# A graph network of four blocks: the first layer's target rows fetched in a stage of their own, the edge lists read straight from the inputs, and two prefetches of target rows by GpSimd

**Profiler page.** One profiled execution on the slowest core, in us unless ns is written; L12 is line 12 of the kernel. 1 busy time (PEld: TensorE's weight loads), 2 busy tenths in 40 slices (PEclk: granted clock), 3 DMA queues, 4 the chain that ended last, 5 costly groups with the idle time before them and its releaser, 6 DMA issues. The chain is left out here.

```text
span 5784.8 us, 105438 instructions
## 1 busy us (share of the span) xinstructions
PE 4497.3 (78%) x24851; PEld 3351.3 (58%) x24851; DVE 3664.0 (63%) x13925; ACT 2760.9 (48%) x6045; POOL 3556.8 (61%) x3609
## 2 busy tenths in 40 slices
PE   2897946669998998635767746999999898776774
PEld 1575734447786687534655534666666685443774
DVE  4897845546775787744358737899999403443652
ACT  0497945543783585533211100888888422222431
POOL 0477767740660471075767750888888675777687
PEclk9998967779999999955989879999999757888887
DMA  3365656659888887844677769888898434443564
GB/s 107 118 217 165 202 173 207 209 170 317 271 276 267 280 289 260 281 150 154 231 219 157 141 117 265 274 283 284 283 285 284 139 116 146 142 147 114 133 117 64
DMA packets 726797, 1164.91 MB, mean 201 GB/s; under 512 B 104781, under 2 KB 387647, under 8 KB 726270
## 3 DMA queue, kind: packets, MB, share of 16 engines
q1 hardware_dynamic: 556220, 936.12, 50.0%
q0 software_dynamic: 134400, 161.92, 13.7%
q10 hardware_dynamic: 36000, 64.94, 3.0%
HBM read 638.98 MB, written 545.66 MB: 205 GB/s over the span
## 5 line engine op out<-in xcount | busy, mean ns | idle before, releaser
L1080 POOL DMA_INDIRECT G_V<-layer_rows,i_tb x400 | 379.9, 950 | 576.7 <-POOLq L257 431.1
L1104 PE MATMUL bank<-first_last_indicators,G_V 125*128 (+1 forms) x1600 | 267.4, 289 | 180.5 <-DVE G_V L1739 180.5
L2521 POOL TENSOR_TENSOR P_gA<-P_x,bn_scale 128x512 f32<-128x512 f32 x196 | 250.8, 1280 | 227.1 <-DMA P_x<-node_table 203.1
L1912 POOL DMA_INDIRECT node_table<-H_out,H_rows_of_src x200 | 326.1, 1631 | 101.8 <-issue 55.5
L1912 POOL DMA_INDIRECT out<-O_out,i_srcf x200 | 320.7, 1603 | 101.6 <-issue 55.7
L1080 POOL DMA_INDIRECT G_x<-node_table,i_src x200 | 192.8, 964 | 306.4 <-POOLq L257 245.7
L1104 PEld LDWEIGHTS bank<-first_last_indicators,G_V 125*128 125x128 f32 x1600 | 271.3, 256 | 184.6 <-issue 129.9
L2602 ACT ACTIVATE P_xh<-P_xh,P_nb,P_rs 128x128 f32<-128x128 f32 x784 | 320.2, 479 | 0.0
L1444 PE MATMUL bank<-B_S,B_V 127*128 127x125 f32 x2000 | 279.6, 285 | 47.5 <-DVE B_S L1420 37.8
L1008 POOL DMA_INDIRECT degree_and_position<-es_posf,es_i_position x200 | 197.2, 986 | 179.2 <-DMA dst_keys<-dst_keys 118.6
L1444 PEld LDWEIGHTS bank<-B_S,B_V 127*128 127x128 f32 x2000 | 255.6, 199 | 59.3 <-issue 49.1
(11 more groups left out here) (465 smaller groups left out, 14184.3 us busy)
## 6 DMA issues: line engine op xcount, KB each, us to landing
P_x<-node_table SPq DMA_DIRECT2D x196, 512.0 KB
x_and_h<-P_xh SPq DMA_DIRECT2D x195, 512.0 KB
B_V<-values SPq DMA_DIRECT2D x250, 256.0 KB, 2.7
BN_g<-node_table SPq DMA_DIRECT2D x195, 256.0 KB
out<-P_out SPq DMA_DIRECT2D x195, 256.0 KB
node_table<-G_xg SPq DMA_DIRECT2D x97, 512.0 KB
values<-G_V SPq DMA_DIRECT2D x150, 256.0 KB
layer_rows<-A_a SPq DMA_DIRECT2D x100, 256.0 KB, 3.3
```

What stands on the lines that cost most here:

```text
L1080: pool.indirect_dma_start(out=rows[u][:, c, :], out_offset=None, in_=table, in_offset=index_of(index, i, c)).then_inc(landed[u], 16)
L1104: last = nc.tensor.matmul(m.bank[7][:, bass.ds((i * TILE + c) * 2, 2)], V[0:EP, c, :], m.ind[0:EP, bass.ds(i * TILE + c, 1), :].rearrange( ...
L1912: pool.indirect_dma_start(out=table, out_offset=index_of(index, i, c), in_=out[u][:, c, :], in_offset=None, bounds_check=table.shape[0] - ...
L2521: nc.gpsimd.tensor_tensor(t[v % 2][:], x[v][:, :, D:2 * D], m.Arow[:].unsqueeze(1).to_broadcast([128, TILE, D]), ALU.mult)\
```

**Timings so far.**

| what | us |
|---|---|
| median of 3 runs | 5776.05 (5771.94 to 5776.87) |
| the profiled execution | 5786.49, span 5784.8 |
| weights, order and setup | 0 to 203.5 |
| positions, lookup | 203.5 to 738.5 |
| A, A_shared | 738.5 to 1277.0 to 1289.4 |
| B1 | 1289.4 to 1461.5 |
| G1 to P3 | 1461.5 to 4544.8 |
| G4, G4_shared | 4544.8 to 4810.4 to 4822.5 |
| B5 | 4822.5 to 5362.4 |
| leaving | 5362.4 to 5784.8 |

**Computes.**

```
def sage_mean(h, Wn, Ws, b):                    # block 1, three of these
    return h @ Ws.T + b + (segment_sum(h[src], dst) * inv_deg) @ Wn.T
block1: sage_mean three times, relu after the first and the second
block2: h = (mean_by_dst(h[src] - e) @ WO.T + bO + mean_by_src(h[dst] - e) @ WI.T + bI
             + h @ WS.T + bS) / 3, then batch norm over the nodes
block3: m = segment_sum(h[src] @ Wmsg.T + bmsg + embed[type], dst);  gru_cell(m, h)
block4: t = h @ W.T + b;  mean over the edges of each src of t[dst], 0 where there are none
```

**Patch.**

- **Weights.** `load_weights` becomes a class. Its loads are issued by ACT in the first block of `order_edges`; PE turns the matrices and ACT copies them in the block of `edges_setup`; POOL does the splitting there. One block less.
- **Lists.** SP loads the edge lists from the inputs, in the first block of `order_edges`, ahead of the copies of `edge_attr`, which move to the second block ahead of the `If`. If `dst` were unsorted, the lists would be loaded again.
- **Histogram.** It takes its sources from an own load (any order of edges gives the same counts) and stands in the block of the index tables: groups 0 to 7 between the chain's steps, the other 42 behind it, in banks 6 and 7.
- **Layer 1's targets.** A no longer gathers `x[dst]`, normalises, transposes or stores it. A new stage function `first_layer` takes the place of `layer(.., 1, ..)`: it gathers the target rows (8 slots), stores them, normalises them on DVE and ACT, transposes them on PE, and does layer 1. POOL fetches 4 of the 50 groups at the end of its work in A and 2 in A_shared. The keys have one bank instead of two.
- **Edge GRU.** POOL fetches 2 groups of target rows at the end of its work in G4 and 2 in G4_shared; B5 gathers the rest.

The core of the diff:

```
+class RowsAhead:
+    def fetch(self, pool, groups):
+        for g in range(self.fetched, self.fetched + groups):
+            gather(pool, None, self.index, g, g % self.count, self.table, self.whole, self.landed)
+        self.fetched += groups
 def edges_start(nc, m, a, targets):            # stage A, GpSimd
                 def body(i, u, f):
                     f.after(s_h, i - 4)
-                    f.landed(s_xo, i - 4, u)
-                    gather(pool, f, m.i_src, i, u, a["x"], xs_whole, s_gs)
-                    gather(pool, f, m.i_dst, i, u, a["x"], xd_whole, s_gd)
+                    gather(pool, f, m.i_src, i, u, a["x"], xs_whole, s_g)
                 every(pool, n, body)
+                targets.fetch(pool, 4)
...
+def first_layer(nc, m, a, targets):            # stage B1, VectorE
+                    if has(i):
+                        f.landed(s_g, i, w, 64)
+                        ln.stats(dve, f, i, u, [xd[w][:, c, :] for c in range(TILE)])
+                    if has(i - 1):
+                        ln.finish(f, i - 1, (u - 1) % 4)
+                        row_selectors(nc, m, f, i - 1, (u - 1) % 4, bK, S, s_row, s_sel, s_agg)
+                    if has(i - 4):
+                        f.after(s_T, i - 4)
+                        f.landed(s_ro, i - 8, u)
+                        nc.vector.tensor_copy(rows[u][:], bR[u % 2][0:EP, :]...).then_inc(s_r, 1)
...                                             # stage B1, TensorE
+                    key_row(nc, m, f, i, bK, s_row, s_sel, behind=1)
+                    if has(i - 2):             # transposes of the targets to bH, then
+                        add_up(nc, m, f, i - 2, v, V, S, bA[v % 2], s_V, s_sel, s_agg)
+                    if has(i - 4):             # back to rows, bR, then s_T
+                    if has(i - 3):
+                        nc.tensor.matmul(bM[v % 2][:, 0:EG], m.w["self1"], hdT[v][:], start=True, stop=False)
+                        nc.tensor.matmul(bM[v % 2][:, 0:EG], m.w["neigh1"], agg[v][:], start=False, stop=True)
...
-def key_row(nc, m, f, i, bank, s_row, s_sel):
+def key_row(nc, m, f, i, bank, s_row, s_sel, behind=2):
-        f.after(s_sel, i - 2)
+        f.after(s_sel, i - behind)
...
 def messages(nc, m, a, targets):               # stage G4, GpSimd
                 every(pool, n, body)
+                targets.fetch(pool, 2)
-    share_segments(nc, m, "G4_shared")
+    share_segments(nc, m, "G4_shared", gpsimd=lambda pool: targets.fetch(pool, 2))
 def gru(nc, m, a, targets):                    # stage B5, GpSimd
-                    if f.has(i + 2):
+                    if f.has(i + 2) and i + 2 >= targets.fetched:
                         f.after(s["fin"], i - 6)
-                        f.after(s["T"], i - 2)
...
 def edges_setup(nc, m, a, weights, lists):     # VectorE; TensorE has the same groups
+            early(0, 1)
             dve.wait_ge(s_t, 4)
...
+            early(2, 3, 4)
             dve.wait_ge(s_t, 6)
...
+            early(5, 6, 7)
             dve.wait_ge(s_t, 7)
...
+            sweep(dve, EARLY, n, n - 1, count, back=EARLY - 1, ahead=0, special=0)
```

More of the change, by code:

```diff
@@ L604, in _ @@
                 sp.dma_start(b[:], a["dst"][SPAN - 1:SPAN - 1 + (EP - 1) * SPAN].rearrange("(p t) -> p t", t=SPAN)[:, 0:2]).then_inc(s_d, 16)
[L605 to L611 removed]
+                lists.sources(sp, a)
+                sp.wait_ge(lists.s_prev, 1)
+                lists.load(sp, a)
+            @block.scalar
+            def _(act):
+                weights.load(act)
+            @block.gpsimd
+            def _(pool):
+                nc.gpsimd.memset(lists.rows[3][0][0:1, :], -1).then_inc(lists.s_prev, 1)
+                weights.constants(pool)
             @block.vector
@@ L625, in _ @@
             def _(pe):
+                pe.wait_ge(weights.s_ms, 6)
                 pe.wait_ge(s_v, 3)
@@ L658, in _ @@
                         sp.dma_start(ea[:], a["edge_attr_128"].rearrange("(p t) f -> p t f", t=T)[:, bass.ds(i * TILE, TILE), :]).then_inc(s_e, 16)
+                    lists.landed(sp)
+                    sp.wait_ge(s_o, n * 256)
+                    lists.load(sp, m.edge)
+                    lists.landed(sp, times=2)
             @block.vector
@@ L760, in sb @@
         return keep.enter_context(nc.sbuf_tensor("es_" + name, shape, dt))
-    ri = [[sb(f"r_{k}{c}", [TC, EP], I32) for c in range(2)] for k in ("dst", "src", "typ", "prev")]
+    ri = lists.rows
     rf = [[sb(f"f_{k}{c}", [TC, EP]) for c in range(2)] for k in ("dst", "src", "typ", "prev")]
@@ L851, in _ @@
             dve.wait_ge(s_pad, 8)
-            dve.wait_ge(s_ld, 16 * 9)
+            dve.wait_ge(s_any, 4)
+            dve.wait_ge(s_16, 2)
+            lists.landed(dve)
             for k in range(4):
@@ L1062, in edges_setup, with __init__, every @@
     keep.close()
-def every(pool, n, body):
-    for i in range(n):
+    lists.stack.close()
+    weights.early.close()
+class RowsAhead:
+    def __init__(self, nc, m, name, index, table, width, count):
+        self.stack = ExitStack()
+        self.index, self.table, self.count, self.fetched = index, table, count, 0
+        self.whole = [self.stack.enter_context(nc.sbuf_tensor(f"{name}_{k}", [128, TILE, width], F32)) for k in range(count)]
+        self.landed = m.sems(name + "_landed", count)
+    def fetch(self, pool, groups):
+        for g in range(self.fetched, self.fetched + groups):
+            gather(pool, None, self.index, g, g % self.count, self.table, self.whole, self.landed)
+        self.fetched += groups
+def every(pool, n, body, first=0):
+    for i in range(first, n):
         body(i, i % 4, Flow(pool, lambda g: 0 <= g < n))
@@ L2310, in gru @@
     with Phase(m, "B5") as P:
-        x_whole = P.slots("x", [128, TILE, 2 * D], count=8)
-        x = [t[0:np_] for t in x_whole]
+        x = [t[0:np_] for t in targets.whole]
         out_whole = P.slots("out", [128, TILE, D])
```

622 lines of the change are left out of this document (375 added, 247 removed).

**Predicted.** The prediction took A and B5 as bound by POOL, B1 by PE. Its terms, -220 + 166 - 55 + 17.4 - 4.5 = -96, took the profiled 5786.5 to 5690, forecast 5680 by the median; range 5612 to 5765.

**Effect.** Faster: a run takes 2.6% less time than it did.

The changed kernel takes 5624.5 us (median of 4 runs, 5614.9 to 5625.0) against 5774.0 before: a ratio of 0.9737, interval 0.9724 to 0.975, 149.5 us less. The forecast was 5680; the time lies in its range, near the fast end, and the sign and the main steps held, but the gain was 1.6 times the one worked out. The profiled execution took 5624.5, its span 5622.7.

The account below looks back on a forecast made before the run.

Parts of the forecast that it names:

- The loop between PE and ScalarE: In A, PE's next product waits for ScalarE's copies; claimed to bind at 5.10 us a group at the high clock level.
- s = 0.2: In A and B1, the assumed share of time at PE's low clock level; gives 5.68 and 6.45 us a group.
- the 40 around the loop: In A, time outside the 49 group turns: 40 us, taken from 49.5 before.
- The ring: In B1, PE's keys, VectorE's selector, PE's turning back and VectorE's copy wait on each other: 6.05 us a turn at high clock.
- the two hand-overs: In B1's turn, two crossings between engines, claimed to cost 0.43 us.
- the term for chain and early groups: In the setup, VectorE's chain with eight histogram groups: 40 us of work and waits, 6 hidden, so 34.
- Drains: In G4, A_shared and G4_shared, prefetching makes stages wait for GpSimd's queue to empty: +5.5, +6.1 and +5.8, together +17.4 us.
- B5, -4.5 said: In B5, groups fetched ahead gain only at the start, where PE waited 3.63 us for rows: -4.5 us.
- The low clock: Rival for A and B1: waits keep PE at the lower clock level; up to +96 us, 5872; chance 0.13.
- the break-even of 0.70: In A and B1, the granted clock from which point on the whole change loses.
- That the ring doesn't bind: Rival for B1: it runs at GpSimd's pace, 266 us, 72 less, kernel 5608; chance 0.10.
- The third rival: Rival for the setup: weight loads or edge_attr copies hold things back, chain some 35 us later, kernel 5715; chance 0.08.

Follow-up runs that it names:

- the second of before: The kernel before, without any edit, profiled once more: 5772.4 us.

**Why the prediction was right, and where it was too small.**

**A, -220 said, about -246 measured (-248.5 between the two profiles, -243.8 to the second of before).** The loop between PE and ScalarE binds as said: 5.10 us at the high level was the figure, 5.09 the turn. The term that was mis-sized is the share of time at the low level. I took s = 0.2, so 5.68 a turn; in the loop (730 to 960) the clock is 1.00, and the stretch's 0.92 comes from what lies in front of the loop and behind it. 49 x 5.09 + 40 = 289 is nearly the measured 289.9, so the 40 around the loop held too. One of the signs to look for failed: POOL was said to be idle in A, and in the loop it issues almost without a pause.

**B1, +166 said, +155.7 measured.** The ring is there, and two edits that open it in different places take B1 to 245 and 252. Its size at the high level was 5.66 us, not 6.05. In the turn from 1010.97 TensorE's part is 2.14 us (1.99 said), VectorE's 3.42 (3.63 said), and the two hand-overs are 0.10 together (0.43 said). The mean of the last 45 turns is 6.51 (1005.32 to 1298.49), against 6.45: more turns than one in five were partly at the low level, and from 1100 on the turns at the full clock, too, take 6.0 to 6.1 us; what makes these longer than 5.66 is not shown. The two errors cancel, and that the turn came out right is luck. What is left, 10 us, is the first turns, three of them at 2.7 to 3.4 us, while the ring was not closed.

**Setup, -55 said, -49.5 measured at its end.** Start of the chain 31.7 said, 32.59 seen. The loop of 42 was put at 65.7 and came at 69.55: the term for chain and early groups, 34 us, was 37, because GpSimd's work beside it slows VectorE's tiles, which I had not seen (moving that work away gave 3.2 back). Behind it the 42 groups took 1.4 us more than the 74.7 said (69.55 to 145.62).

**Drains, +17.4 said, +8.1 measured.** For G4 5.5 was said and 6.1 came. In the two shared stages I used G4's 7.95 us of drain; behind only eight gathers it is 2.2, so the stages grew by 0.8 and 1.2 where 5.8 and 6.1 were said. The drain of one stage was carried to another without a row for it. What sets its length is open: the number of gathers alone does not, as behind the 400 of A in the kernel before it was 4.4 us (1239.37 to 1243.76).

**B5, -4.5 said, -1.9 measured.** The gain is there at the start: the first transposes stand behind their sum without a wait, and GpSimd's first wait ends 4.5 us earlier in the stage than before (42.4 against 46.9 us behind its begin). The rest of the stage keeps less than half of it, which is within what B5 varies by. With G4's and G4_shared's cost the GRU's part is a loss of about 5 to 6.5 us, as the experiment without it shows. That sign was in the sum already: -4.5 + 5.5 + 6.1.

**The rivals.** The low clock did not come in A's loop; in B1 it came in one turn of two in the later part, and both stages, at 0.92 and 0.89, stayed far from the break-even of 0.70. The rule of the Trainium skill cited there (TensorE: Matmul & The Clock Gate, section HAM oscillation — how this bites in real kernels) is about bursts of matmuls that are shorter than the waits between them. Neither ring is such a case, so that "by that rule this rival would hold in both stages" was wrong: PE works 4.1 us a turn and waits 1 in A, and works 3.9 and waits 2.2 in B1. The level fell in B1 all the same, which this rule does not tell, and not in A. That the ring doesn't bind was wrong here, and its price of 266 us too high, as it counted 49 gathered groups: where the ring is open, B1 takes 245. The third rival fell: the lists landed early.

Against the median the sum was 55 us short: 28 from A, 10 from B1, 9 from the drains, about 16 from stages that nobody touched (with the 10.4 already taken off), less 5 in the setup and 3 in B5. The forecast's own band began at 5632, for a clock that never falls; 5624.5 lies below it, and would lie inside it, near 5640, without those 16 us, which no term of the prediction has.

**What to carry to other kernels.**

When a bound of two stages is moved from one to the other, look for the ring that the new loop closes: a single buffer that lets an engine begin its turn only after the other's last step costs the sum of both engines' work, and moving one instruction by a turn takes it out (here 82.7 us, more than half of what the whole change gave). Then look at the turn again, since the next ring or engine may lie close behind (4.68 us with PE and ScalarE, 4.98 with GpSimd). Work fetched ahead pays only as far as the next stage's first bound: in B1 it filled the pipeline, in B5 it became 18 us of waiting. Read the clock level of a loop from its own turns, at both levels: with waits of about 1 us a turn A's loop kept the high one here, and with 2.2 us B1 lost it in every second turn of its later part.

**What the runs showed of the hardware that was not expected.**

GpSimd and VectorE slow each other here: a one-hot tile of 125x256 was recorded with 0.28 us alone and up to 1.56 us beside GpSimd's selects (the pair of tiles 0.42 and 1.59), and GpSimd's four selects took 4.08 us there and 2.27 in the kernel before with VectorE idle. It is not always both: beside the loop the selects kept their 2.28 us. The drain of GpSimd's queue at a block's end was 2.2 us after eight gathers, 7.95 after the 200 of G4 and 4.4 after the 400 of A before. TensorE's clock changed level from turn to turn in a loop whose longest wait was 2.5 us (B1 from 1070 on), and opening the ring, with the same instructions, brought the stage from 0.89 to 0.97.
